# First stage of a quantised attention kernel rewritten: order of the sums, of the quantising, and where Wo is summed

### What does this kernel compute?

```python
def _act_quant(x):                       # per token
    scale = 127 / clip(max(abs(x), axis=-1), 1e-5)
    return clip(round(x * scale), -128, 127) / scale

def _weight_quant(w):                    # per tensor: values -1, 0, 1
    scale = 1.0 / clip(mean(abs(w)), 1e-5)
    return clip(round(w * scale), -1, 1) / scale

def _bitlinear(x, w):
    return einsum('...i,oi->...o', _act_quant(x), _weight_quant(w))

x0     = _layernorm(x)
normed = _layernorm(x0, ln_w, ln_b)      # 512 x 1024
q = rope(_bitlinear(normed, Wq))         # 32 heads of 32; Wq 1024 x 1024
k = rope(_bitlinear(normed, Wk))         # 8 groups;      Wk 256 x 1024
v =      _bitlinear(normed, Wv)
out = softmax(q k^T / sqrt(32)) v
x = x + _bitlinear(out, Wo)              # Wo 1024 x 1024
```

### What was edited?

- The norm's weights are loaded as 128x8 each and spread over partitions by TensorE transposes into PSUM; before, two 512 KB broadcasts came through the DMA queue. Small loads go through ScalarE's queue.
- The norm factors are formed once for all four tiles; for tiles 0 and 1 VectorE multiplies by the norm weight directly, for tiles 2 and 3 GpSimd does. The conversion of the activations to integers moves from VectorE to GpSimd.
- Wk, Wv and Wq are summed on ScalarE alone, Wq in four pairs of slices. The total of Wq comes behind the K and V products on TensorE.
- Wq is quantised in eight units of two slices by half of the outputs, all of the first half first. Three units are divided on GpSimd, none on VectorE; two are converted on ScalarE, one on VectorE, five on GpSimd. The rotation of the keys is interleaved with VectorE's clips.
- Wo's rounding moves to GpSimd and Wo's sums (ScalarE) to the start and the steps 1 to 9 of the attention; its total is formed at step 12. The stream of pieces has w_q first and Wo last, and ends four steps earlier.

```diff
-WARM_QUERIES, WARM_OUT, WARM_NORM = 20, 10, 24
-WARM_PROJECT = (24, 10)
+WARM_QUERIES, WARM_OUT, WARM_NORM = 8, 10, 24
+WARM_PROJECT = 24
...
 # project, TensorE
+            for i, rows in enumerate((lnw_rows, lnb_rows)):
+                for k in range(KC):
+                    mm = pe.transpose(rows[:, k * P:(k + 1) * P], lnc[:, i, k:k + 1].broadcast_to([P, P]), id32[:])
+                mm.then_inc(ln_full, 1)
...
+            pe.wait_ge(summed_q, KC // 2)
+            total(TOTAL_Q, [wpart[:, i:i + 1] for i in range(KC // 2)])
+            keep_warm(pe, WARM_QUERIES, psX, Wt[:, 0, 0:P], Wt[:, 0, 0:S])
+            for u in range(UNITS_Q):
+                n, kp = divmod(u, KP)
...
+                for k in (2 * kp, 2 * kp + 1):
+                    for t in range(QT):
+                        mm = pe.matmul(psQ[2 * n + t], aT[:, k, t * P:(t + 1) * P],
                                        Wt[:, k, 2 * KV + n * S:2 * KV + (n + 1) * S], start=(k == 0), stop=(k == KC - 1))
...
-            pe.wait_ge(spaced_o, 1)
-            total(TOTAL_O, [wsum[:, WO, j:j + 1] for j in range(ROWS_O)], [(summed[WO], j + 1) for j in range(ROWS_O)])
-            keep_warm(pe, WARM_PROJECT[1], psP[0], Wt[:, 0, 0:P], Wt[:, 0, 0:S])
 # project, ScalarE
             act.wait_ge(scaled[WQ], 1)
-            for k in range(KC):
-                if not divided_on_dve(k):
-                    divide(WQ, raw_q[:, k, :])
-            keys_high()
-            for j in range(1, ROWS_O - 2):
-                sum_wo(j)
+            for u in range(UNITS_Q):
+                if u not in SCALED_ON_POOL:
+                    scale_unit(u)
+                if u in (1, 2, 4, 6):
+                    values_high((1, 2, 4, 6).index(u))
+                if u - 1 in LIMITED_ON_ACT:
+                    limit_unit(u - 1)
+            act.activation(junk[:, 0, :], nat_o[0], ACT.Abs, accum_out=wsum_o[:, 0:1])
+            keys_high()
 # project, GpSimd
+            scale_unit(3)
+            limit_unit(0)
+            scale_unit(5)
+            limit_unit(1)
+            limit_unit(2)
+            scale_unit(7)
+            limit_unit(4)
+            turn_keys(0)
+            turn_keys(1)
+            limit_unit(5)
+            turn_keys(2)
+            turn_keys(3)
             for i in range(HALF_TURNS):
                 if i < HALF_TURNS - 1:
                     turn_queries(i)
+                if i == 0:
+                    keys_low()
 # project, VectorE
             scale_of(WQ, TOTAL_Q, D * D)
-            for j in range(2, 4):
-                round_wo(j)
...
+            for u in range(UNITS_Q):
+                clip_unit(u)
+                if u >= 3 and u < 7:
+                    turn_keys(u - 3)
             for i in range(HALF_TURNS):
                 buf, at = turn_half(i)
                 if i == 2:
                     dve.wait_ge(k_lo, 1)
 # attend
-STREAM = (("woT", KC * D), ("wq", KC * D - LATE), ("ra", KC * (NE + E)))
+STREAM = (("wq", KC * D - LATE), ("ra", KC * (NE + E)), ("woT", KC * D))
+STREAM_STEPS = STEPS - 4
+SUMS_EARLY, SUM_STEPS, TOTAL_AT = 3, (1, 3, 5, 7, 9), 12
 # attend, ScalarE
             lay_stack(1, 0)
+            for j in range(SUMS_EARLY):
+                sum_wo(j)
             lay_max(0)
             exps(0)
...
+                if step in SUM_STEPS:
+                    sum_wo(SUMS_EARLY + SUM_STEPS.index(step))
 # attend, GpSimd
             pool.wait_ge(zeroed, 6)
+            pool.wait_ge(spaced_o, 1)
+            for j in range(ROWS_O):
+                pool.wait_ge(nat_o_in[j], 16)
+                round_row(pool, nat_o[j], step_o[:, j:j + 1]).then_inc(nat_o_round, 1)
 # attend, VectorE
-            for i in pieces_at(STEPS - 1):
-                split_low(i)
```

More of the change, by code:

```diff
@@ L138, with spacing, round_row, weight_scale @@
 ROWS_K, ROWS_O = KV // P, D // P
+def spacing(dve, ch, steps, pos, mean, total, size):
+    ch.link(dve.tensor_scalar(mean, total, 1.0 / size, None, ALU.mult))
+    ch.link(dve.tensor_scalar(steps, pos, mean, None, ALU.mult))
+    ch.link(dve.tensor_scalar(steps.bitcast(I32), steps.bitcast(I32), EXPONENT, None, ALU.bitwise_and))
+    return dve.tensor_scalar(steps, steps, 1.5, None, ALU.mult)
+def round_row(eng, row, step):
+    return eng.tensor_scalar(row, row, step, step, ALU.add, ALU.subtract)
+def weight_scale(dve, ch, wm, wr, n, total, size):
+    ch.link(dve.tensor_scalar(wm[:, n:n + 1], total, 1.0 / size, EPS, ALU.mult, ALU.max))
+    return dve.reciprocal(wr[:, n:n + 1], wm[:, n:n + 1])
+def rows_of_wo(keep):
+    places = [keep["Wo"]] + keep["late"]
+    rows = [p[:].bitcast(F32).rearrange("p (j n) -> p j n", n=D) for p in places]
+    return [r[:, j, :] for r in rows for j in range(r.shape[1])]
 def project(nc, a, keep):
@@ L155, in project @@
         nat_k = sb("nat_k", [P, ROWS_K, D], F32)
-        own_o = sb("nat_o", [P, ROWS_O // 2, D], F32)
-        kept_o = keep["Wo"][:].bitcast(F32).rearrange("p (j n) -> p j n", n=D)
-        nat_o = [rows[:, j, :] for rows in (own_o, kept_o) for j in range(ROWS_O // 2)]
         Wt = sb("Wt", [P, KC, 2 * KV + D], F16)
+        lnc = sb("lnc", [P, 2, KC], F32)
         lnw = sb("lnw", [P, D], F32)
-        lnb = sb("lnb", [P, D], F32)
         cs = sb("cs", [P, NT, DH], F32)
@@ L200, in project @@
[L200 to L203, removed]
+        psA = ctx.enter_context(nc.psum_tensor("p_psA", [P, 4, S], F32))
+        psT = [ctx.enter_context(nc.psum_tensor(f"p_psT{i}", [P, S], F32)) for i in range(2)]
+        psX = ctx.enter_context(nc.psum_tensor("p_psX", [P, S], F32))
+        psW = ctx.enter_context(nc.psum_tensor("p_psW", [P, 4], F32))
@@ new lines, in project @@
+        turned_act = [bank[:].bitcast(F16) for bank in psT]
+        lnw_rows = psA[:, 0:2].rearrange("p a n -> p (a n)")
+        lnb_rows = psA[:, 2:4].rearrange("p a n -> p (a n)")
+        psQ = [psT[0][:], psT[1][:], psX[:], psA[:, 0]]
+        GUESS_K, TOTAL_V, TOTAL_K, TOTAL_Q = range(4)
+        x_in = [sem(f"x_in{t}") for t in range(NT)]
+        ident_in, ln_in, angles_in, pos_k_in, pos_o_in = sem("ident_in"), sem("ln_in"), sem("angles_in"), sem("pos_k_in"), sem("pos_o_in")
+        nat_k_in, raw_k_in, raw_v_in = sem("nat_k_in"), sem("raw_k_in"), sem("raw_v_in")
@@ L210, in project @@
[L210 to L215, removed]
+        kv_full, kv_free = sem("kv_full"), sem("kv_free")
+        q_full = sem("q_full")
+        guessed_k, nat_k_round = sem("guessed_k"), sem("nat_k_round")
@@ L216, in project @@
+        summed_k, summed_v, summed_q = sem("summed_k"), sem("summed_v"), sem("summed_q")
+        totalled, total_read = sem("totalled"), sem("total_read")
+        scaled = [sem(f"scaled{n}") for n in range(3)]
+        rounded_act, rounded_pool = sem("rounded_act"), sem("rounded_pool")
         rounded = [sem(f"rounded{n}") for n in range(3)]
@@ L270, in _, with total @@
         def _(pe):
-            def total(use, chunks, ready=None):
+            def total(use, chunks):
+                if use == TOTAL_V:
+                    pe.wait_ge(total_read, 1)
+                elif use >= TOTAL_K:
+                    pe.wait_ge(scaled[(WV, WK)[use - TOTAL_K]], 1)
                 for i, src in enumerate(chunks):
-                    if ready is not None:
-                        pe.wait_ge(*ready[i])
-                    mm = pe.matmul(psW[use % 2][:], ones[:], src, start=(i == 0), stop=(i == len(chunks) - 1))
+                    mm = pe.matmul(psW[:, use:use + 1], ones[:], src, start=(i == 0), stop=(i == len(chunks) - 1))
                 mm.then_inc(totalled, 1)
@@ L305, in _ @@
                 for k in range(KC):
[L306 to L314, removed]
-            for k in range(KC):
-                if k < KC - 1:
-                    pe.wait_ge(limited[WQ], k + 1)
-                else:
[L319 to L322, removed]
+                    mm = pe.matmul(psA[:, t], aT[:, k, t * P:(t + 1) * P], Wt[:, k, 0:2 * KV], start=(k == 0), stop=(k == KC - 1))
@@ new lines, in sum_wq @@
+            def sum_wq(i):
+                for k in (2 * i, 2 * i + 1):
+                    act.wait_ge(raw_q_in[k], 16)
+                if i >= 1:
+                    act.wait_ge(summed_q, i)
+                else:
+                    act.wait_ge(summed_k, 1)
+                add_pair(raw_q[:, 2 * i:2 * i + 2, :], wpart[:, i:i + 1]).then_inc(summed_q, 1)
+            act.dma_start(id32[:], a["ident"]).then_inc(ident_in, 16)
+            act.dma_start(lnc[:, 0, :], a["ln_w"]).then_inc(ln_in, 16)
@@ L393, in _ @@
+            act.dma_start(lnc[:, 1, :], a["ln_b"]).then_inc(ln_in, 16)
+            act.dma_start(pos_k[:], a["pos_k"]).then_inc(pos_k_in, 16)
+            act.dma_start(cs[:], a["cos"].rearrange("(t p) d -> p t d", p=P)).then_inc(angles_in, 16)
+            act.dma_start(sn[:], a["sin"].rearrange("(t p) d -> p t d", p=P)).then_inc(angles_in, 16)
+            act.dma_start(pos_o[:], a["pos_o"]).then_inc(pos_o_in, 16)
             act.wait_ge(fixed, 2)
-            for t in range(NT):
```

(100 more changed lines are left out.)

345 lines of the change are left out of this document (162 added, 183 removed).

### What does the profiler show before the change?

One profiled execution on the slowest core, in us unless ns is written; L12 is line 12 of the kernel. 1 busy time (PEld: TensorE's weight loads), 2 busy tenths in 40 slices (PEclk: granted clock), 3 DMA queues, 4 the chain that ended last, 5 costly groups with the idle time before them and its releaser, 6 DMA issues. The chain is left out here.

```text
span 295.1 us, 5052 instructions; the slowest of 8 cores (291.0 to 295.1 us)
## 1 busy us (share of the span) xinstructions
PE 211.1 (72%) x1947; PEld 129.0 (44%) x1947; DVE 232.2 (79%) x476; ACT 164.5 (56%) x240; POOL 133.8 (45%) x100
## 2 busy tenths in 40 slices
PE   0000224985498587988988796789898989988885
PEld 0000113331135233555655565344587866654461
DVE  0799988799994678999999989748686366786674
ACT  0046666679373369979989595130797544331330
POOL 0064555139575334996879788000007997000000
PEclk9999999999969779879999999599999999999999
DMA  6799999100000981242332400000499100000003
GB/s 135 232 370 279 300 304 320 77 1 2 0 0 6 282 296 62 74 142 74 91 127 74 143 10 1 2 0 2 123 315 343 76 2 2 0 1 2 0 0 144
DMA packets 12664, 32.58 MB, mean 110 GB/s; under 512 B 5216, under 2 KB 5344, under 8 KB 12000
## 3 DMA queue, kind: packets, MB, share of 16 engines
q1 hardware_dynamic: 12640, 32.25, 34.9%
HBM read 31.18 MB, written 1.05 MB: 109 GB/s over the span
## 5 line engine op out<-in xcount | busy, mean ns | idle before, releaser
L1029 POOL TENSOR_TENSOR a_lo<-a_pt 128x512 f16<-128x512 f32 x41 | 51.6, 1276 | 23.6 <-ACT a_pt L972 23.5
L972 ACT ACTIVATE a_pt<-a_psS,cst 128x512 f32<-128x512 f32 x64 | 41.8, 682 | 9.9 <-PE a_psS L864 9.6
L1048 DVE TENSOR_REDUCE a_nm<-a_psM 128x1 f16<-128x512 f32 x60 | 39.2, 683 | 4.3 <-PE a_psM L836 4.2
L836 PE MATMUL a_psM<-a_st 96*128 96x512 f16 x60 | 24.2, 414 | 7.3 <-DVE a_nm L1048 7.3
L877 PE MATMUL a_psO<-heads,a_pt 128*128 128x33 f16 x256 | 26.0, 181 | 4.0 <-DVE xt L1060 3.9
L864 PE MATMUL a_psS<-a_st 97*128 97x512 f16 x64 | 25.8, 403 | 3.1 <-ACT a_pt L972 2.0
L1499 POOL TENSOR_SCALAR b_raw<-b_raw 128x1024 f32<-128x1024 f32 x8 | 8.5, 1066 | 38.7 <-ACT Wo L1463 38.7
L877 PEld LDWEIGHTS a_psO<-heads,a_pt 128*128 128x128 bf16 x256 | 22.1, 98 | 8.8 <-DVE a_lo L1052 3.6
L879 PE MATMUL a_psO<-heads,a_lo 128*128 128x33 f16 x256 | 25.6, 179 | 0.0
L878 PE MATMUL a_psO<-heads,a_pt 128*128 128x32 f16 x256 | 25.6, 179 | 0.0
L1052 DVE TENSOR_TENSOR a_lo<-a_pt 128x512 f16<-128x512 f32 x23 | 25.2, 1104 | 0.0
(11 more groups left out here) (252 smaller groups left out, 635.7 us busy)
## 6 DMA issues: line engine op xcount, KB each, us to landing
p_raw_q<-wqT SPq DMA_DIRECT2D x8, 512.0 KB, 16.4
a_raw<-woT SPq DMA_DIRECT2D x8, 512.0 KB, 3.5
b_raw<-wout SPq DMA_DIRECT2D x8, 512.0 KB, 9.7
xt<-x SPq DMA_DIRECT2D x4, 512.0 KB, 9.1
p_nat_o<-wo_nat SPq DMA_DIRECT2D x4, 512.0 KB, 19.6
Wo<-wo_nat SPq DMA_DIRECT2D x4, 512.0 KB, 17.7
a_raw<-wq SPq DMA_DIRECT2D x4, 512.0 KB, 3.7
b_raw<-wq SPq DMA_DIRECT2D x4, 512.0 KB, 8.3
```

Source lines behind the costliest of these rows:

```text
L836: pe.matmul(bank[:], st[0:96, g % ST_RING, 1 + pr, t * P:(t + 1) * P], st[0:96, g % ST_RING, 0, :], start=True, stop=True).then_inc(m_full, 1)
L972: act.activation(pt[:, h % 3, c, :], psS[step % 2][:], ACT.Exp, scale=cst[:, 0:1]).then_inc(s_free, 1)
L1029: ins = pool.tensor_tensor(lo[:, h % 3, c, :], pt[:, h % 3, c, :], pt_hi[h % 3][:, c, :], ALU.subtract)
L1048: dve.tensor_reduce(nm[:, g % 2, t, pr:pr + 1], bank_of(w)[0][:], AX.X, ALU.max, negate=True).then_inc(m_free, 1)
```

### How fast was the old version?

| what | us |
|---|---|
| median of 3 runs (lowest, highest) | 298.14 (297.37, 298.31) |
| the profiled execution, its own time | 296.99 |
| its span on the slowest core | 295.1 |
| VectorE busy over the span | 232.2 (79%) |
| TensorE busy | 211.1 (72%) |
| ScalarE busy | 164.5 (56%) |
| GpSimd busy | 133.8 (45%) |

### What was predicted before the run?

The prediction took VectorE to bound the first stage, and summed 298.1 - 7 (first stage) + 2 (attention) - 1 (tail) to 292 us, range 286.5 to 296.5.

### What happened to the run time?

Change in run time: +8.9%.

The changed kernel takes 324.48 us (324.13 to 325.04, 4 runs) against 298.19 for the kernel before on the same chip: 1.089 times as long, 95% interval 1.0865 to 1.0915. The profiled execution has a span of 323.1 us on its slowest core.

What follows compares the result with a forecast made beforehand.

Steps and rivals of the forecast that it cites:

- GpSimd's eight roundings mostly fit in its 9.4 us of idle time: Attention: Wo's eight roundings, 0.77 us each on VectorE, move to GpSimd and are mostly absorbed by its idle time.
- The K and V products 5 us earlier, at 45: First stage: the K and V products, which started at 50.3 us, were expected about 5 us earlier, at 45.
- The first stage 7 us shorter: First stage: relieved of VectorE work and the wait for Wo's total, it should end about 7 us earlier.
- Wq's scale, forecast 6.5 us earlier: First stage: Wq's scale, known at 62.3 us before, expected at 56, its total right behind the K and V products.
- where 18.5 had been forecast: First stage: scale to last unit grows from 16 to about 18.5 us, with the keys' rotation inside VectorE's clips.
- the wait of 2.2 us for Wo's total: End of first stage: VectorE's 2.2 us wait for Wo's total was expected to be gone.
- 2 us for late start and sums in the attention: Attention: a late start and five later ScalarE sums aren't all absorbed by busy VectorE and ScalarE; charged 2 us.
- the strongest opposite case of the prediction: Attention: ScalarE hands on all 10 us of new sums, first stage gains only 6, kernel 302 us; slower overall 0.09.
- 1 us less by a split taken from VectorE: Tail: it loses one split on VectorE, expected to save about 1 us.
- VectorE is what bounds the first stage: First stage: taken as bound by VectorE, with short waits for engines it hands work to and takes it from.

### Why was the prediction wrong?

The prediction said 292 us, from a first stage 7 us shorter, an attention 2 us longer and a tail 1 us shorter. The kernel took 324.5.

**The main cause** is the price of two GpSimd instructions. Work went from VectorE to GpSimd in forms that GpSimd executes 3.2 to 3.4 times as slowly as a multiply-add of the same size and operands. Subtract-min on a 128x1024 tile takes 3.68 us and add-subtract 3.85, with all other engines idle; multiply-add takes 1.10, or 1.19 with a per-partition operand. The four conversions of the activations and the eight row roundings of Wo were rewritten as multiply-adds, on the same engine and in the same places (called "both rewrites" below). The kernel then took 304.1 us where the kernel before took 296.3: the loss fell from 8.9% to 2.8%, and 7.8 us were left of 26.3.

- *"GpSimd's eight roundings mostly fit in its 9.4 us of idle time."* This is the step that failed. The prediction gave the roundings no duration. To fit, the eight could take some 1.2 us each, which is what GpSimd's multiply-adds take in the kernel before (1.0 to 1.4 us for 1024 columns). No line of that kernel had GpSimd do an add-subtract. The roundings took 30.8 us. GpSimd came to its low halves 21.5 us later within the attention than before, and the first exponentials, behind ScalarE's sums of the rounded rows, came 9.1 us later. With the roundings alone rewritten, the attention took 10.8 us less and the kernel 1.055 times as long as the kernel before in place of 1.089, though the instructions were then twice as many. At the price of one multiply-add for each row the roundings do fit: GpSimd was then done with the rows in 8.9 us and idle for 3.7 us before its first low half.
- *The K and V products 5 us earlier, at 45.* They began at 59.0, 8.6 us later than before. The conversion of the activations, at 0.67 us a tile on VectorE, was counted as taken away there, and its 3.9 us a tile on GpSimd were put at nothing in the path: activations to integers, transposes, and the conversion of Wk behind them on GpSimd. With the conversions alone rewritten as multiply-adds, the first stage fell by 9.7 us. Even with both rewrites the products began at 48.7, only 1.6 us earlier than before, right behind GpSimd's conversion of Wk. So this term was too large even without the slow form.
- *The first stage 7 us shorter.* With both rewrites the stage ends 3.5 us earlier by the medians of the cores, 5.6 on the slowest core of each run (87.8 against 93.4). The direction was right and the size too large. Wq's scale, forecast 6.5 us earlier, came 3.0 us earlier. From it to the last unit it took 16.9 us (59.2 to 76.0) where 18.5 had been forecast, and the wait of 2.2 us for Wo's total was gone, as forecast.
- *2 us for late start and sums in the attention.* Too small in any case. With both rewrites the attention was still 10.2 us longer than before, and its first exponentials alone came 4.8 us later (14.6 us into it, 9.8 before). It is not what the strongest opposite case of the prediction had named, ScalarE's 10 us of sums handed on: with these sums cut from 1024 to 8 columns the kernel went from 315.1 to 315.0 us where each row was one slow add-add, and from 303.7 to 303.4 where each row was one multiply-add. It is not mainly GpSimd's amount of rows either: with one multiply-add for each row in place of two, the kernel took 1.023 times the time of the kernel before, against 1.028. At an equal clock from 20 to 40 us into it, the two cuts together shortened the attention by some 3 us (124.1 to 120.9), and 6.4 us over the kernel before were left. Twenty more idle products in 5 us of TensorE's idleness ahead of the attention left the kernel at 1.027.

  The loss arises ahead of the first exponentials and in the first 16 of 64 steps. With both rewrites all cores are there granted 0.50 or 0.51 of TensorE's clock for 20 us, and five of eight 0.65 for the next 20, where most cores had 0.83 before. In 10 us of this part, with one multiply-add for each row, TensorE was busy 96% at half clock. That the clock is the cause is argued from rows, not shown. The new order of the stream of weights and the later total of Wo weren't tried alone, and they stay open as causes of this rest.
- *1 us less by a split taken from VectorE.* From step 56 to the last exponentials it took 6.3 us with both rewrites in place of 7.3, but from there to the end of the attention 27.0 us in place of 25.7, so nothing was left of the gain.
- *VectorE is what bounds the first stage.* The kernel before fits this. The change turned it round: VectorE waited 19.3 us in one piece for a total that stands behind the K and V products, and these hung on GpSimd. A bound read from the profile holds for the order of work that it was read from.

The Trainium skill, page "GPSIMD Engine Reference", section "4.1 Engine selection", advises VectorE for elementwise work, and says that GpSimd's one-input operations are roughly at line rate. For multiply-add and min-max the runs roughly agree, with 1.10 us for 1024 columns against 0.69 for a multiply-add on VectorE. For subtract-min, add-subtract and add-add they don't, with 3.7 to 3.9 us, and here the measurement decides.

### What carries over to other kernels?

Price an instruction that moves to another engine in exactly the form that it will have there: engine, pair of operations and operands. Where the profile holds no line of that form, time it alone before moving work, or write it in a form that has one. On GpSimd here, 1.0 * x + (-M) costs less than a third of subtract with min, and even two multiply-adds beat one add-subtract (2.3 us against 3.9 for a row). And a rewritten instruction can uncover the next limit: here the two rewrites took the loss from 26.3 to 7.8 us, and no gain came out.

### What did the runs show of the hardware?

- GpSimd's tensor_scalar on 128x1024 from f32, with the other engines idle: multiply-add 1.10 us, min-max 1.10, subtract alone 2.83, subtract-min 3.68, add-subtract 3.85. Add-add took 3.77 inside a kernel. A single operation can thus cost more than a fast pair, and neither the count of operations nor whether a subtraction is among them tells the cost.
- VectorE and GpSimd slow each other on such instructions, but far less than the form does: VectorE's 128x1024 multiply-add takes 0.69 us alone and 1.32 on average beside GpSimd; GpSimd's goes from 1.10 to between 1.31 and 1.41.
- With TensorE's 5 us without work ahead of the attention filled by idle products, its granted clock in the 20 us after it was between 0.57 and 0.74 in place of 0.50, and the kernel was no faster (1.027 times the kernel before, against 1.028).
